# Small-table rows gathered apart, value weights split by GpSimd, tile 0's queries normalised first

### What is the reference?

```python
token_embeds = token_table[token_ids]
cat_table = concatenate([op_table, var_table, const_table, struct_table, special_table])   # 40 small rows, then the rest
h = concatenate([token_embeds, cat_table[token_ids]], axis=-1)
x = layernorm(h)
q, k, v = (x @ Wq), (x @ Wk), (x @ Wv)        # reshaped to 16 heads of 64
q, k = rmsnorm(q, q_rms_w), rmsnorm(k, k_rms_w)
u_n = u / maximum(norm(u), 1e-6)
gate = softplus(einsum('bthd,hd->bht', k, u_n) / sqrt(D))
bias = -dist * omega_eff * gate               # causal
y = softmax(q @ k.T * scale + bias) @ v
h = h + y @ Wproj
```

### What does the change do?

For tiles 0 and 1 the special half of E and a staging tile `apart` are set to zero, the small-table rows go into `apart` without a wait for the other two loads, and VectorE adds `apart` to E before the statistics. GpSimd's order becomes: loads of tile 0, its small rows, loads of tile 1, its small rows, loads of tile 2, the two value-weight splits (which VectorE did before), then loads of tile 3 and the rest as it was. The work on `u` moves behind tile 0's statistics on ScalarE and VectorE. In tile 0 the queries get their own square root and reciprocal and are scaled before the keys' sums, tile 1 is normalised and transposed ahead of tile 0's value projection, and its statistics move behind the `wgf` work.

```diff
+        apart = STQ[:, 0:2, :].bitcast(F32)
...
-            e.wait_ge(w_split, 6)
+            e.wait_ge(wv_split, 2)
             e.dma_start(wp, ...).then_inc(ld_wp, 16)
...  GpSimd
+            ch.inc(g.memset(E[:, 0:2, HALF:C], 0.0))
+            ch.inc(g.memset(apart[:, :, :], 0.0))
+            ch.wait(e)
             e.wait_ge(idx_ready, 1)
...
+            def gather_small_apart(t):
+                e.indirect_dma_start(apart[:, t, :], None, small_d, idx(ids, t),
+                                     bounds_check=NSMALL - 1, oob_is_err=False).then_inc(small_in[t % 2], 16)
...
             gather(0)
-            gather(1)
             for s in (ld_small, ld_small2, ld_small3, ld_small4):
                 e.wait_ge(s, 16)
-            gather_small(0)
+            gather_small_apart(0)
+            gather(1)
+            gather_small_apart(1)
             gather(2)
-            gather_small(1)
+            for half in range(2):
+                n = WST + half
+                e.wait_ge(wh_ready, n + 1)
+                g.tensor_tensor(wl[:, half, 2, :], wst[:, n % WST, :], wh[:, half, 2, :].bitcast(F32), ALU.subtract).then_inc(wv_split, 1)
             gather(3)
...  ScalarE, the loop over the six weight halves
-                if n == 1:
-                    e.wait_ge(ld_u, 64)
-                    a.activation(tmp[:, :, :], ub[:, :, :], ACT.Square).then_inc(u_sq, 1)
                 if n == 3:
-                    e.wait_ge(u_red, 1)
-                    a.activation(un[:, :], un[:, :], ACT.Sqrt).then_inc(u_norm, 1)
                     ...
                     normed(0, 0)
+                    e.wait_ge(ld_u, 64)
+                    a.activation(tmp[:, :, :], ub[:, :, :], ACT.Square).then_inc(u_sq, 1)
                     e.wait_ge(xt_done, 1)
                     a.activation(XH[:, 0, :, :]..., ACT.Copy).then_inc(xh_ready, 1)
-                if n == 5:
-                    (square root and normalisation of tile 1)
+                    e.wait_ge(u_red, 1)
+                    a.activation(un[:, :], un[:, :], ACT.Sqrt).then_inc(u_norm, 1)
...  ScalarE, step
+                if first:
+                    e.wait_ge(bn_ready, 2)
+                    a.activation(ls[:, 1, :], mv[:, 1, 1:2], ACT.Sqrt, bias=eps_t[:, 0:1]).then_inc(ln_sqrt, 1)
+                    e.wait_ge(redq_done, 1)
+                    a.activation(sr[:, 0:H], ms[:, 0:H], ACT.Sqrt, bias=eps_t[:, 0:1], scale=1.0 / D).then_inc(srq_ready, 1)
+                    normed(1, 1)
+                    e.wait_ge(xt_done, 2)
+                    a.activation(XH[:, 1, :, :]..., ACT.Copy).then_inc(xh_ready, 1)
                 e.wait_ge(k_done, t + 1)
...  TensorE, step
                 if first:
-                    e.wait_ge(w_split, 6)
+                    e.wait_ge(xl_ready, 1)
+                    xt(2, 1)
+                    e.wait_ge(wv_split, 2)
                     project(VB, 2, r, (0, 1)).then_inc(v_done, 1)
-                    e.wait_ge(w_split, 7)
+                    e.wait_ge(w_split, 5)
+                    e.wait_ge(xl_ready, 2)
...  VectorE, stats and the order of the start
+                if t < 2:
+                    ch.inc(v.tensor_tensor(E[:, t, HALF:C], E[:, t, HALF:C], apart[:, t, :], ALU.add))
+                    ch.wait(e)
...
+            for n in range(4):
+                split_w(n)
             stats(0, 0, 0)
             ch.wait(e)
             aggregate(0)
             norm(0, 0)
-            split_w(3)
+            e.wait_ge(u_sq, 1)
+            v.tensor_reduce(un[:, :], tmp[:, :, :], AX.X, ALU.add).then_inc(u_red, 1)
             xt_low(1, 0)
+            (the products of u and the weights, before between split_w(1) and split_w(2))
...
-            split_w(4)
-            split_w(5)
             stats(1, 1, 0)
...  VectorE, step
+                if first:
+                    norm(1, 1)
+                    e.wait_ge(srq_ready, 1)
+                    ch.inc(v.reciprocal(rr[:, 0:H], sr[:, 0:H]))
+                    ch.wait(e)
+                    normed(QN, QB, 0, qn_ready)
+                    xt_low(2, 1)
                 e.wait_ge(sqk_ready, t + 1)
```

More of the change, by code:

```diff
@@ L255, in tower @@
         idx_ready = sem("idx_ready")
+        wv_split, srq_ready = sem("wv_split"), sem("srq_ready")
         ids_cast, ids_turned = sem("ids_cast"), sem("ids_turned")
@@ L845, in _ @@
                     normed(0, 0)
+                    e.wait_ge(ld_u, 64)
+                    a.activation(tmp[:, :, :], ub[:, :, :], ACT.Square).then_inc(u_sq, 1)
                     e.wait_ge(xt_done, 1)
                     a.activation(XH[:, 0, :, :].rearrange("p a n -> p (a n)"), bank(TA)[:, C:2 * C], ACT.Copy).then_inc(xh_ready, 1)
-                if n == 5:
-                    e.wait_ge(bn_ready, 2)
-                    a.activation(ls[:, 1, :], mv[:, 1, 1:2], ACT.Sqrt, bias=eps_t[:, 0:1]).then_inc(ln_sqrt, 1)
-                    normed(1, 1)
+                    e.wait_ge(u_red, 1)
+                    a.activation(un[:, :], un[:, :], ACT.Sqrt).then_inc(u_norm, 1)
             def evac_q(t, r, n, k):
@@ L873, in step @@
                 a.activation(SQ[:, 0:H, :].rearrange("p h d -> p (h d)"), QB.rearrange("p a n -> p (a n)"), ACT.Square).then_inc(sqq_ready, 1)
+                if first:
[5 more added lines that the diff above has]
+                    e.wait_ge(xt_done, 2)
+                    a.activation(XH[:, 1, :, :].rearrange("p a n -> p (a n)"), bank(TA)[:, C:2 * C], ACT.Copy).then_inc(xh_ready, 1)
                 e.wait_ge(k_done, t + 1)
@@ L879, in step @@
                     rows_out(1, 5, slice(P * 8, AHEAD))
-                if not last:
+                if not last and not first:
                     e.wait_ge(xt_done, t + 2)
@@ L885, in step @@
                 e.wait_ge(redk_done, t + 1)
-                a.activation(sr[:, :], ms[:, :], ACT.Sqrt, bias=eps_t[:, 0:1], scale=1.0 / D).then_inc(sr_ready, 1)
+                ks = slice(H, 2 * H) if first else slice(0, 2 * H)
+                a.activation(sr[:, ks], ms[:, ks], ACT.Sqrt, bias=eps_t[:, 0:1], scale=1.0 / D).then_inc(sr_ready, 1)
                 if not near_end:
@@ L1142, in step @@
                 last.then_inc(g_done, 1)
-                if not last_t:
+                if not last_t and not first:
                     xt(t + 2, 1 - r)
@@ L1434, in _ @@
             norm(0, 0)
-            split_w(3)
+            e.wait_ge(u_sq, 1)
+            v.tensor_reduce(un[:, :], tmp[:, :, :], AX.X, ALU.add).then_inc(u_red, 1)
             xt_low(1, 0)
+            e.wait_ge(ld_u, 64)
+            v.tensor_tensor(wqk[:, :], qwb[:, :], kwb[:, :], ALU.mult)
+            ch.inc(v.tensor_tensor(ub[:, :, :], ub[:, :, :], kwb[:, :].rearrange("p (o d) -> p o d", o=1).broadcast_to([P, H, D]), ALU.mult))
             e.wait_ge(u_norm, 1)
@@ L1456, in _ @@
             v.tensor_tensor(wg[:, :, 1, :], wgf[:, :, :], wg[:, :, 0, :].bitcast(F32), ALU.subtract).then_inc(w_split, 1)
-            norm(1, 1)
             def evac_k(t, r, n):
@@ L1465, in evac_k, with normed @@
                                   bank((TB, TA)[k]).bitcast(F16).rearrange("p (h n) -> p h n", n=P)).then_inc(stk_filled, 1)
+            def normed(dst, src, k, s):
+                v.tensor_tensor(dst[:, :, :], src.rearrange("p a (h d) -> p (a h) d", d=D),
+                                rr[:, H * k:H * (k + 1)].rearrange("p (h o) -> p h o", o=1).broadcast_to([P, H, D]), ALU.mult).then_inc(s, 1)
             def step(t, r, n):
@@ L1482, in step @@
                 e.wait_ge(sr_ready, t + 1)
-                ch.inc(v.reciprocal(rr[:, :], sr[:, :]))
+                ks = slice(H, 2 * H) if first else slice(0, 2 * H)
+                ch.inc(v.reciprocal(rr[:, ks], sr[:, ks]))
                 if not near_end:
@@ L1489, in step @@
                                 rr[:, H:2 * H].rearrange("p (o h) -> p o h", o=1).broadcast_to([P, 2, H]), ALU.mult).then_inc(gl_ready, 1)
[L1490 to L1496, removed]
+                if not first:
+                    normed(QN, QB, 0, qn_ready)
+                if not near_end:
+                    norm(t + 2, r)
+                at_least(e, kw_ready, t)
+                normed(KN, KB, 1, kn_ready)
                 if not first:
```

### Where does the old version spend its time?

One profiled execution on the slowest core, in us unless ns is written; L12 is line 12 of the kernel. 1 busy time (PEld: TensorE's weight loads), 2 busy tenths in 40 slices (PEclk: granted clock), 3 DMA queues, 4 the chain that ended last, 5 costly groups with the idle time before them and its releaser, 6 DMA issues.

```text
span 1026.9 us, 21109 instructions
## 1 busy us (share of the span) xinstructions
PE 963.0 (94%) x7705; PEld 585.2 (57%) x7705; DVE 874.1 (85%) x1697; ACT 671.8 (65%) x1144; POOL 595.2 (58%) x547
## 2 busy tenths in 40 slices
PE   2899999969999999999999999999999999898996
PEld 1678777734545445445445455544544555896664
DVE  6788899897998899899799789789799786685898
ACT  4577777745666666666666766666666677566883
POOL 5788897644655655754755655755656657202453
PEclk9899999998999999999999999999999999899997
DMA  4244445495024015013212302402401100100002
GB/s 167 78 150 138 134 146 163 155 258 122 16 63 111 17 43 126 22 42 101 47 38 79 74 22 65 104 22 63 105 22 52 48 2 1 25 1 1 2 1 82
DMA packets 89806, 74.61 MB, mean 73 GB/s; under 512 B 7256, under 2 KB 85064, under 8 KB 89704
## 3 DMA queue, kind: packets, MB, share of 16 engines
q1 hardware_dynamic: 87591, 69.07, 23.9%
q0 software_dynamic: 1536, 2.11, 0.8%
q10 hardware_dynamic: 576, 2.10, 0.6%
HBM read 46.64 MB, written 27.61 MB: 72 GB/s over the span
## 4 chain that ended last, share of the span: by engine, by line
PE 59%; DVE 16%; issue 10%; POOL 8%; ACT 4%; DMA 2%; SPq 1%; POOLq 0%; ACTq 0%; DVEq 0%
PE PS L1190 19%; PE PS L1171 10%; PE PS L1225 9%; PE PS L1230 9%; PE PS L1292 4%; DVE acc L443 3%; DVE mxp L1516 3%; PE PS L1202 3%; POOL KT L737 2%; DVE PS L1513 2%; PE PS L1320 1%; POOL E L629 1%; POOL E L622 1%; POOL E L623 1%; PE PS L1228 1%
## 5 line engine op out<-in xcount | busy, mean ns | idle before, releaser
L964 ACT ACTIVATE PB<-PS,bts 128x512 f32<-128x512 f32 (+3 forms) x640 | 382.1, 621 | 169.6 <-PE PS L1230 157.2
L443 POOL TENSOR_TENSOR acc<-acc,PB 128x512 f32<-128x512 f32 (+3 forms) x304 | 330.0, 1097 | 147.5 <-ACT PB L964 142.9
L1516 DVE TENSOR_REDUCE mxp<-PS 128x1 f32<-128x512 f32 x384 | 257.2, 685 | 67.1 <-PE PS L1171 66.9
L1190 PE MATMUL PS<-PB,V 128*64 128x512 f32 (+3 forms) x1280 | 288.9, 529 | 0.0
L1171 PE MATMUL PS<-A,BM 128*64 128x512 f16 (+3 forms) x1280 | 227.5, 355 | 10.0 <-DVE mxp L1516 5.8
L1225 PE MATMUL PS<-B,A 128*64 128x512 f16 (+3 forms) x1280 | 229.1, 348 | 1.5 <-DVE mxp L1516 1.2
L1230 PE MATMUL PS<-B,A 128*64 128x512 f16 (+3 forms) x1280 | 229.2, 348 | 0.0
L443 DVE TENSOR_TENSOR acc<-acc,PB 128x512 f32<-128x512 f32 (+1 forms) x208 | 174.7, 840 | 6.0 <-ACT PB L964 5.5
L1225 PEld LDWEIGHTS PS<-B,A 128*64 128x64 f16 x1280 | 78.5, 110 | 93.3 <-issue 54.7
L1513 DVE CUSTOM_DVE_ANT_0 PS<-PS,mask_m 128x128 f32<-128x128 f32 (+3 forms) x256 | 123.4, 492 | 0.8 <-PE PS L1171 0.7
L1230 PEld LDWEIGHTS PS<-B,A 128*64 128x64 f16 x1280 | 77.3, 110 | 69.4 <-issue 40.3
(11 more groups left out here) (208 smaller groups left out, 1408.4 us busy)
## 6 DMA issues: line engine op xcount, KB each, us to landing
v_d<-VS SPq DMA_DIRECT2D x16, 512.0 KB, 3.2
qT_d<-STQ SPq DMA_DIRECT2D x8, 1024.0 KB, 5.4
kT_d<-STK SPq DMA_DIRECT2D x8, 1024.0 KB, 7.5
B<-qT_d SPq DMA_DIRECT2D x32, 256.0 KB, 4.7
A<-kT_d SPq DMA_DIRECT2D x32, 256.0 KB, 2.8
V<-v_d SPq DMA_DIRECT2D x32, 256.0 KB, 3.6
BM<-qT_d SPq DMA_DIRECT2D x32, 128.0 KB, 4.8
B<-qT_d SPq DMA_DIRECT2D x32, 128.0 KB, 3.6
```

What stands on the lines that cost most here:

```text
L443: eng.tensor_tensor(dst, dst, src, ALU.add).then_inc(added(iv, k, hd)[0], 1)
L964: a.activation(PB[:, unit % P_RING, c0:], s_bank(unit)[:, c0:], ACT.Exp, bias=bts[:, par, hd, s_:s_ + 1], scale=0.125).then_inc(exp_done, 1)
L1190: last = pe.matmul(o_bank(b)[rows, c0:], V[:, j, rows], PB[:, (2 * k + hd) % P_RING, c0:], start=j == 0, stop=j == block_tiles(b) - 1)
L1516: v.tensor_reduce(to, src, AX.X, ALU.max).then_inc(mx_read, 1)
```

### How fast was the old version?

| | |
|---|---|
| time, median of 3 runs | 1028.66 us (1026.58 to 1030.04) |
| time of the profiled execution | 1028.67 us |
| its span | 1026.9 us |
| its mean granted TensorE clock | 0.981 of full speed |
| PE busy | 963.0 us (94%) |
| DVE busy | 874.1 us (85%) |
| ACT busy | 671.8 us (65%) |
| POOL busy | 595.2 us (58%) |

### Did it help?

The kernel now needs 0.92% more time.

The kernel became slower: 1038.34 us (median; 1037.45 to 1038.61) against 1029.26 us for the kernel before on the same chip, a ratio of 1.0092 with a 95% interval of 1.008 to 1.0104. The forecast was 1032.6 us with a range of 1028.5 to 1036.5: the kernel became slower, as forecast, but by more than twice as much, and the time lies outside the range.

The account below looks back on a forecast made before the run. TensorE was taken as the limit from tile 2 on, so only the start counts: 1028.7 + 3.4 (later gate's copy) + 0.5 (clock) = 1032.6 us, with a range of 1028.5 to 1036.5.

Parts of the forecast that it names:

- this queue decides: GpSimd, start: two added 1024-column operations ahead of tile 0's KW, each about 2.60 us, delay tile 1's gate's copy; slower 0.60.
- KW of tile 0 would come 5 us later: GpSimd, tile 0: KW at about 44 us instead of 39.00, as some waits behind tile 3's load shrink.
- not 19.5: GpSimd, start: the splits can't start before ScalarE has rounded the value weights, estimated near 19.5 us.
- the rival that the prediction named: GpSimd, start: added work fits into load waits, KW isn't late, tile 1 3.5 us earlier, 1025.2 us; chance of faster 0.12.
- the gate's copy of tile 1 would come 3.4 us later: Tile 1: of KW's 5 us delay ScalarE gets back 1.56, so the copy TensorE waits for comes 3.4 us later.
- put at 1.56 us: ScalarE, before the keys' squares: it gets back the 1.56 us that it waited for TensorE.
- 0.5 us for TensorE's clock behind its wait in tile 1: TensorE, tile 1: idles some us; 0.5 us allowed for a lower granted clock, 0.78 after such a gap before.
- the first projection would start 2 us and tile 1 3.5 us sooner: TensorE, start: small rows don't wait, VectorE loses two splits: projection some 2 us sooner, tile 1 some 3.5 before 36.93.
- The gap that the new order was to close: TensorE, ahead of tile 1's projections: with queries scaled first, the 4.25 us gap shrinks or moves.
- carried on unaltered, as forecast: From tile 2 on TensorE is the limit (11.03 of 11.30 us busy), so tile 1's end shift reaches the kernel's end.

### Why the prediction had the side right and the size too small

**The main cause, as said.** The kernel took 1038.34 us instead of 1029.26 because the two splits hold up GpSimd's queue. The prediction held that this queue decides: the keys' product KW of tile 0 waits behind the two splits, ScalarE's copy of the keys behind KW, tile 1's squares behind that, and TensorE behind VectorE's copy of the gate's products (the gate's copy), which follows the sums of the squares. That is what happened. KW started at 46.47 us instead of 39.00, and the gate's copy of tile 1 came 5.78 us later. With nothing but the two splits moved to GpSimd, the kernel before took 1037.85 us instead of 1028.48, the whole loss; with the whole change but the splits back on VectorE it took 1031.96. With the splits left on GpSimd but the masks and memsets moved behind KW, tile 1's copy came 3.08 us earlier and the kernel took 1034.01 us. In the traces of the changed kernel and of all six variants of it or of the kernel before, the gate's copy of tile 1 starts 4.62 to 4.64 us after KW of tile 0 ends, wherever KW lies; in the kernel before it is 6.08 us (KW ended at 41.60), for there ScalarE waited for TensorE as well.

**The step that failed: KW of tile 0 would come 5 us later.** It came 7.47 later. The forecast had tile 3's first load, right behind the splits, 6.1 us later and let 1.1 us of that vanish, since waits for loads further on would shrink. They didn't: from tile 3's first load to KW it took 20.44 us before and 20.48 after, so all that was put ahead of that load (25.99 instead of 18.56) went through. And the splits started at 20.93 us, not 19.5, as ScalarE rounds the value weights behind the square and the root of `u`, which now stand there; so that load was 7.43 us late. For the same reason the rival that the prediction named, that the splits fit into GpSimd's waits for loads and the kernel becomes faster, didn't come about.

**Mis-sized with it: the gate's copy of tile 1 would come 3.4 us later.** It came 5.78 later. What ScalarE gets back, as it no longer waits for TensorE, was put at 1.56 us, and it was near that: its copy of the keys came 7.24 us later (48.87 - 41.63), the squares of the keys 5.57 (50.73 - 45.16), so 1.67 came back.

**Mis-sized: 0.5 us for TensorE's clock behind its wait in tile 1.** It was 2.0. TensorE waited 5.86 us, its granted clock was 0.50 in the four microseconds around the end of the wait and 0.75 in the next four, and the gate's copy of tile 2 lay 7.76 us behind instead of 5.78. With the wait filled by repeated, useless matmuls the clock was 1.00 and the copies of tiles 1 and 2 lay 11.66 us apart instead of 13.31 (11.33 in the kernel before), though the filling ran some 0.3 us past the end of the wait; the median was 1037.21 us, a fall of 1.1 us that isn't clear of the noise by itself. In the kernel before, the clock was down behind the gap of 4.25 us ahead of tile 1 as well (0.78 over 12 us), but what that cost is in its 1029 us already; the fall behind the new wait, inside tile 1, came on top. The Trainium skill, "TensorE: Matmul & The Clock Gate", section "Why this matters for your kernels", advises against idle gaps between bursts of matmuls, as they lower the throughput behind them; the trace with the filled wait agrees, with 1.65 us less between the two copies.

**Wrong, without weight for the end: the first projection would start 2 us and tile 1 3.5 us sooner.** The first projection came at 20.08 us instead of 20.97, and tile 1's at 39.27 instead of 36.93, later. The statistics of tile 0 began earlier (14.05 instead of 17.13 us), but then ScalarE's table load for the square root stood on the path, and the square and sum of `u` ahead of the low half of tile 0. From the timeline of the changed kernel:

```profile
14.78 1.28 ACT L854 ACT_TABLE_LOAD   x1 [2.90 <-DVE mv L1431]
16.08 0.29 ACT L854 ACTIVATE ls<-mv,eps_t 128x1 f32<-128x1 f32 x1
...
18.43 1.22 DVE L1456 TENSOR_REDUCE un<-QN 128x16 f32<-128x1024 f32 x1 [1.61 <-ACT QN L857]
19.57 0.41 DVE L1446 TENSOR_TENSOR XL<-PS,XH 128x256 fp32r<-128x256 f32 x1
...
20.08 0.76 PE L1106 MATMUL PS<-wh,XH 128*128 128x512 f32 x1 [1.89 <-issue]
...
34.52 0.66 PE L1098 MATMUL PS<-ident,XN 128*128 128x128 f32 x2 [6.94 <-ACT XN L844]
```

The table load of 1.28 us starts when VectorE's statistics arrive, where before it ran ahead of them, for the root of `u` (at 15.47 us, with the statistics done at 17.77); TensorE then starts 1.89 us behind its transposition. The gap that the new order was to close moved ahead of tile 0's value projection and grew to 6.94 us.

**Where TensorE did start sooner, it didn't pay.** With the splits on VectorE and TensorE's old order in tile 0, TensorE reached the gate's products of tile 1 at 41.46 us instead of 44.96, and yet the gate's copy came at 47.64 us, as before (47.68). KW set it there, not TensorE: KW ended at 43.00 us instead of 41.60, mainly because a load ahead of it in GpSimd's queue took 2.02 us instead of 1.00. Having worked ahead, TensorE waited 3.72 us, ran at a mean clock of 0.56 behind that, and the kernel took 1032.07 us against 1029.31. With that wait filled it took 1029.75 against 1029.39, and the gate's copies of tiles 1 and 2 lay 11.34 us apart instead of 13.91. So what this variant lost, some 3 us, was the clock behind a wait that the gained lead had opened. What the lead is worth with KW as early as before, no run shows.

**What stays open.** 7.75 us of the loss are there at the last of the 16 tiles: what was lost by tile 2 was carried on unaltered, as forecast. In the profiled execution some 2 us more come at the start of the attention: the stretch from 212.75 to 257.20 us took 44.45 us at a mean granted clock of 0.81, the same work before 41.70 us at 0.88 (205.00 to 246.70). The change touches no instruction there, and no run isolated it; the executions of the kernel before alone lie up to 3.5 us apart (1026.58 to 1030.04).

### What carries over to other kernels?

Before an operation is moved to an engine that is idle 42% of the time, look at what stands behind it in that engine's queue: GpSimd was idle on average, but at this moment its queue already reached KW 0.8 us after the keys were ready (39.00 against 38.23 us). A lead that an engine wins ahead of a wait set by others is worth nothing, and on TensorE it can cost: the waits of 5.86 and 3.72 us here were followed by a lower clock, so that an idle stretch on the critical path was paid by its length and once more behind it. Work moved out of an engine's way should be followed to the first wait that another engine sets.

### What did the runs show of the hardware that was not expected?

**GpSimd's splits stopped VectorE.** While GpSimd ran them (20.93 to 25.83 us), an operation of VectorE on 16 columns took 2.35 us, and one on 1024 columns 3.08. Timeline of the changed kernel:

```profile
21.16 2.35 DVE L1462 TENSOR_SCALAR un<-un 128x16 f32<-128x16 f32 x1
23.55 0.25 DVE L1464 RECIPROCAL un<-un 128x16 f32<-128x16 f32 x1
23.83 3.08 DVE L1468 TENSOR_TENSOR QN<-wst,KN 128x1024 f32<-128x1024 f32 x1
```

and of the kernel before:

```profile
20.78 0.17 DVE L1438 TENSOR_SCALAR un<-un 128x16 f32<-128x16 f32 x1
...
21.27 1.23 DVE L1444 TENSOR_TENSOR QN<-wst,KN 128x1024 f32<-128x1024 f32 x1
```

The first ended at 23.51 us, where GpSimd's first split ended (20.93 + 2.55 = 23.48), so it waited for the other engine to finish and didn't merely run beside it more slowly. With the splits alone moved, a reduction of VectorE that ran wholly beside one of them took its usual 1.22 us. It went the other way too: with the splits back on VectorE, KW started on GpSimd at 40.34 us, while a product of VectorE ran from 40.17 to 41.39, and took 3.31 us instead of the 2.36 of the changed kernel. The Trainium skill, "SBUF — State Buffer", section "Who interferes with whom", says that the two engines share a pair of ports which one instruction holds for its whole length, that VectorE's `tensor_scalar` and operations with two inputs in SBUF can meet it, and that reductions don't; the traces agree in all three. The splits that were to relieve VectorE thus cost it 4.03 us ((2.35 - 0.17) + (3.08 - 1.23)), more than the 2.35 us that they took on VectorE before.

**A short wait of TensorE doesn't always bring the clock down.** Behind a wait of 2.65 us (the change with the splits on VectorE) the mean clock was 0.66 in the stretch from 49 to 54 us, and tile 2's copy came 12.91 us after tile 1's; behind one of 2.62 us (masks and memsets moved) it was 1.00 from 48 to 58 us, and the copies lay 11.34 us apart, as before (11.33). No run shows what makes the difference.
